# The first two tiles of an FFN layer in other PSUM banks, with their first halves around out_proj

**Profile.** How to read it: one execution, slowest core, us unless ns; L and a number is a source line. 1 busy time by engine, 2 the same in 40 slices (tenths; PEclk the granted TensorE clock), 3 DMA queues, 4 the chain that set the end, 5 groups by cost and what they waited for, 6 DMA issues and landing times.

```text
span 1534.3 us, 27008 instructions
## 1 busy us (share of the span) xinstructions
PE 1320.5 (86%) x9264; PEld 1198.3 (78%) x9264; DVE 1317.0 (86%) x1993; ACT 1202.6 (78%) x2605; POOL 1135.9 (74%) x1351
## 2 busy tenths in 40 slices
PE   7665789898988989898999989888898989898897
PEld 5244679787878888787888878788787878787797
DVE  6989998988989898898989889898989889897852
ACT  6554788888788888878888887878888887886753
POOL 4646687878878787887878788787878888777621
PEclk8575899999999999999999999999999999998999
DMA  7400100101101011110111111010111101010000
GB/s 269 144 21 25 38 30 30 43 30 39 35 23 43 31 43 37 37 36 22 37 37 37 36 37 37 22 41 32 37 37 37 37 30 37 23 44 22 30 3 16
DMA packets 39166, 63.17 MB, mean 41 GB/s; under 512 B 5248, under 2 KB 19456, under 8 KB 38928
## 3 DMA queue, kind: packets, MB, share of 16 engines
q10 hardware_dynamic: 18944, 33.83, 7.2%
q1 hardware_dynamic: 19984, 26.02, 5.3%
HBM read 55.38 MB, written 4.46 MB: 39 GB/s over the span
## 4 chain that ended last, share of the span: by engine, by line
PE 30%; DVE 29%; ACT 28%; issue 9%; POOL 2%; DMA 1%; ACTq 0%; SPq 0%; DVEq 0%; POOLq 0%
DVE S L1680 10%; PE fP L781 7%; PE fP L782 7%; DVE acc L1694 7%; ACT dA L1261 6%; PE fP L769 5%; DVE hP L1714 4%; PE sT L805 3%; ACT Rw L1454 2%; ACT hP L1341 2%; DVE fP L1749 2%; ACT delta L1364 2%; ACT Rw L1389 2%; ACT Ghi L1460 2%; PE hP L769 1%
## 5 line engine op out<-in xcount | busy, mean ns | idle before, releaser
L587 POOL TENSOR_TENSOR S<-X,Bs 128x1024 f32<-128x1024 f32 x255 | 609.0, 2388 | 168.2 <-PE sT L805 133.4
L1680 DVE TENSOR_TENSOR_SCAN S<-dA,S 128x512 f32<-128x512 f32 x512 | 620.6, 1212 | 35.5 <-ACT dA L1261 25.3
L1261 ACT ACTIVATE dA<-delta,A 128x255 f32<-128x255 f32 x1024 | 444.2, 468 | 196.7 <-DVE S L1680 196.1
L781 PE MATMUL fP<-Ghi,w_h 128*128 128x256 f32 x1736 | 438.5, 292 | 0.3 <-ACT Rw L1448 0.3
L782 PE MATMUL fP<-Glo,w_h 128*128 128x256 f32 x1736 | 418.2, 280 | 0.0
L805 PE MATMUL sT<-ident,S 128*128 128x128 f32 x2048 | 325.0, 285 | 82.1 <-DVE acc L1694 79.5
L1694 DVE SCALAR_TENSOR_TENSOR acc<-sT,CT,acc 128x512 f32<-128x512 f32 x480 | 349.0, 730 | 51.4 <-PE sT L805 51.3
L805 PEld LDWEIGHTS sT<-ident,S 128*128 128x128 f32 x2048 | 244.6, 146 | 124.9 <-DVE S L1680 63.9
L781 PEld LDWEIGHTS fP<-Ghi,w_h 128*128 128x128 f32 x1736 | 326.4, 188 | 5.1 <-ACT Rw L1448 2.9
L782 PEld LDWEIGHTS fP<-Glo,w_h 128*128 128x128 f32 x1736 | 327.0, 188 | 0.4
L657 POOL TENSOR_TENSOR Glo<-Rw,Ghi 128x1024 fp32r<-128x1024 f32 x86 | 202.8, 2365 | 75.0 <-ACT Ghi L1460 52.4
(11 more groups left out here) (271 smaller groups left out, 2241.6 us busy)
## 6 DMA issues: line engine op xcount, KB each, us to landing
Bs<-b_rows ACTq DMA_DIRECT2D x128, 256.0 KB, 3.2
xh<-in_x SPq DMA_DIRECT2D x16, 256.0 KB, 2.8
xt<-in_x SPq DMA_DIRECT2D x16, 256.0 KB, 3.1
out<-x SPq DMA_DIRECT2D x15, 256.0 KB, 2.2
Rw<-in_w SPq DMA_DIRECT2D x4, 512.0 KB, 4.2
Rw<-in_h SPq DMA_DIRECT2D x4, 512.0 KB, 5.1
delta<-in_h SPq DMA_DIRECT2D x3, 512.0 KB, 3.6
X<-in_h SPq DMA_DIRECT2D x3, 512.0 KB, 6.5
```

Of the source, the lines that this page charges most:

```text
L587: pool.tensor_tensor(s[:, :, :], X[par][:, :, :], row[:, None, :].broadcast_to([P, DT, T]), ALU.mult).then_inc(scan_pool.sem, 1)
L781: pe.matmul(dst, w[:, i, cols_], hi[:, i, :], start=(j == 0), stop=False)
L1261: a = act.activation(dA[half][:, i, 1:], delta[par][:, d, 1:], ACT.Exp, scale=A[:, d * N + n:d * N + n + 1])
L1680: a = dve.tensor_tensor_scan(pair, dA[half][:, :, :].rearrange("p d t -> p (d t)"), pair, 0.0, ALU.mult, ALU.add)
```

**Old kernel.**

- median of 3 runs (lowest, highest): 1536.96 us (1532.54, 1537.29)
- profiled execution: time, span: 1536.12 us, 1534.3 us
- busy share of the span: PE, DVE, ACT, POOL: 86%, 86%, 78%, 74%
- chain that ended last, by engine: PE 30%, DVE 29%, ACT 28%, issue 9%
- products with `Ghi` and `w_h` (L781), x1736: 438.5 us busy, 292 ns each
- products of out_proj (L769 `fP<-w_out,z`), x240: 76.5 us busy, 490 ns each
- products with `w_in` (L769 `hP<-e_sp,w_in`), x496: 122.5 us busy, 392 ns each
- idle of PE before out_proj, waiting for DVE `z` L1753: 30.3 us in 15 waits, longest 2.1 us

**Reference program.**

```python
x = x + layernorm(mamba_block(layernorm(x)))       # x: (2, 2048, 256), d_inner 512, 16 states
...
out = y @ out_proj_w.T                             # inside mamba_block, y: d_inner 512 -> 256
...
h = silu(tlin(x, w1, w1_s)) * tlin(x, w2, w2_s)    # 256 -> 1024, ternary weights, a scale per row
h = gelu(tlin(h, h1, h1_s))                        # 1024 -> 1024
h = gelu(tlin(h, h2, h2_s))                        # 1024 -> 1024, the layer of the change
y = tlin(h, w3, w3_s)                              # 1024 -> 256
x = x + layernorm(y)
```

**Change tried.** The tiles 0 and 1 of h2 leave the turn of the `fP` banks and are made in `hP[0]` and `hP[1]`, which the head of this body takes up at half step 8 (a new wait there covers the reading of tile 1 by ScalarE). Their 16 products each are split. The first eight, with rows 0 to 3 of `Ghi` and then of `Glo`, are issued at half step 3: those of tile 0 in front of out_proj's products, those of tile 1 behind them. The second eight of both tiles follow at half step 4, behind that half step's `turn`. The tiles 2 to 7 stay one in a half step, from 5 to 10. Tile 1 is thus finished in the same half step as before, tile 0 in the next one. Where the weights are not exact (`some_lo`, a branch that these inputs do not take) both tiles are made whole at half step 4.

```diff
-        USES = (["yT0", "yT1", "out"] + [f"h2_{m}" for m in range(HM)] + ["xfT", "w3"] + ...
+        USES = (["yT0", "yT1", "out"] + [f"h2_{m}" for m in range(2, HM)] + ["xfT", "w3"] + ...
...
+        def bank_h2(gp, m):
+            return hP[m] if m < 2 else ring(gp, f"h2_{m}")
...
                 if hs == 8:
                     pe.wait_ge(head_act.sem, head_act.at(h, "hn"))
                     pe.wait_ge(head_vec.sem, head_vec.at(h - 1, "delta"))
+                    if h >= 3:
+                        pe.wait_ge(end_act.sem, end_act.at(h - 3, "h2_1"))
...
+            def hidden2_first(g, m):
+                pe.wait_ge(head_vec.sem, head_vec.at(g + 2, "delta"))
+                pe.wait_ge(tail_act.sem, tail_act.at(g, "hi1_0"))
+                for k in range(HM // 2):
+                    pe.matmul(hP[m][:, 0, :], w_h2[:, k, m * P:(m + 1) * P], Ghi[:, k, :], start=(k == 0), stop=False)
+                pe.wait_ge(end_pool.sem, end_pool.at(g, "lo1_0"))
+                for k in range(HM // 2):
+                    pe.matmul(hP[m][:, 0, :], w_h2[:, k, m * P:(m + 1) * P], Glo[:, k, :], start=False, stop=False)
+
+            def hidden2_second(g, m):
+                pe.wait_ge(end_pool.sem, end_pool.at(g, "lo1_1"))
+                for k in range(HM // 2, HM):
+                    for half in (Ghi, Glo):
+                        mm = pe.matmul(hP[m][:, 0, :], w_h2[:, k, m * P:(m + 1) * P], half[:, k, :],
+                                       start=False, stop=(k == HM - 1 and half is Glo))
+                mm.then_inc(end_pe.sem, 1)
...
             def end_step(g, gp, hs, tail):
-                if 3 <= hs < 11:
+                if hs == 4:
+                    with pe.If(some_lo[0] != 0):
+                        for m in range(2):
+                            hidden2(g, gp, m, True, tail)
+                    with pe.Else():
+                        for m in range(2):
+                            hidden2_second(g, m)
+                if 5 <= hs < 11:
...
                     if tail and hs == 3:
-                        tail_step(c - 1, 1 - par, hs)
+                        if end:
+                            with pe.If(some_lo[0] != 0):
+                                tail_step(c - 1, 1 - par, hs)
+                            with pe.Else():
+                                hidden2_first(c - 2, 0)
+                                tail_step(c - 1, 1 - par, hs)
+                                hidden2_first(c - 2, 1)
+                        else:
+                            tail_step(c - 1, 1 - par, hs)
...
-                    scaled(g, end_act, end_pe, f"h2_{m}", m, ring(gp, f"h2_{m}"), c_("h2_s", m))
+                    scaled(g, end_act, end_pe, f"h2_{m}", m, bank_h2(gp, m), c_("h2_s", m))
```

More of the change, by code:

```diff
@@ L320, in slot_before @@
             return (c, n - 3) if n >= 3 else (c - 1, n - 3 + N)
-        USES = (["yT0", "yT1", "out"] + [f"h2_{m}" for m in range(HM)] + ["xfT", "w3"] + [f"a{i}" for i in range(HM // 2)]
+        USES = (["yT0", "yT1", "out"] + [f"h2_{m}" for m in range(2, HM)] + ["xfT", "w3"] + [f"a{i}" for i in range(HM // 2)]
                 + [f"b{i}" for i in B_ORDER] + [f"h1_{m}" for m in range(HM)])
@@ L921, in hidden2 @@
                     second = end_pool.sem, end_pool.at(g, "lo1_1")
-                steps, chunk, name = last_reader(g + 2, f"h2_{m}", tail=tail)
-                pe.wait_ge(steps.sem, steps.at(chunk, name))
-                split_products(ring(gp, f"h2_{m}")[:, 0, :], w_h2, slice(m * P, (m + 1) * P), Ghi, Glo, range(HM),
+                if m < 2:
+                    pe.wait_ge(head_vec.sem, head_vec.at(g + 2, "delta"))
+                else:
+                    steps, chunk, name = last_reader(g + 2, f"h2_{m}", tail=tail)
+                    pe.wait_ge(steps.sem, steps.at(chunk, name))
+                split_products(bank_h2(gp, m)[:, 0, :], w_h2, slice(m * P, (m + 1) * P), Ghi, Glo, range(HM),
                                end_piece_used, end_piece_in, g, m * (HM // 2) if stream else None, second)\
                     .then_inc(end_pe.sem, 1)
+            def hidden2_first(g, m):
+                pe.wait_ge(head_vec.sem, head_vec.at(g + 2, "delta"))
+                pe.wait_ge(tail_act.sem, tail_act.at(g, "hi1_0"))
[11 more added lines that the diff above has]
+                mm.then_inc(end_pe.sem, 1)
             def last_product(g, gp, stream, tail):
```

**After the run.** New time over old: 0.9819, so faster.

The kernel with the change takes 1508.34 us (median of 4 runs, 1507.31 to 1509.34) against 1537.12 us (median of 4, 1532.54 to 1539.01) before: a ratio of 0.9819 with a 95% interval of 0.9804 to 0.9833, 28.8 us less.

The account below looks back on a forecast made before the run. The prediction took TensorE to bound the chunk where the change acts. Moved work of 12 us and clock gain of 11 us made 23 us, taken down to 20, giving 1517 us, range 1502 to 1534.

Parts of the forecast that it names:

- The moved work: Eight products of tile 0 fill TensorE's idle wait for `z` before out_proj: 0.9 us in each of 14 chunks, 12 us.
- The clock: At out_proj the granted clock probably no longer falls: 1.7 us a chunk, about half counted, 11 us in 14 chunks.
- VectorE as the limit: VectorE, full from 854 to 858 and waiting 0.45 us at a later gather, leaves about half the clock's 1.7 us.
- for what later stages swallow: Deduction from the summed gain of the whole kernel for later stages: 23 us taken down to 20 us.
- The way to a slower time: Clock still falls, tile 0 reaches ScalarE 0.6 us later, delaying decay factors and scan 14 times: 1545 us; slower, chance 0.10.

**Why the prediction was right, and where it was off.**

The forecast was faster, 1517 us in a range of 1502 to 1534; the kernel takes 1508.34 us, 28.8 us less than before. The main cause of the gain is that the 2.07 us in which TensorE waited for `z` ahead of out_proj now hold eight products that it has to make anyway. This works in two ways of nearly the same size. TensorE's work behind out_proj is shorter by those eight products: a chunk takes 0.94 us less where the clock holds, 12.2 us in 13 chunks, counted from the start of one `z` to the next. And the granted clock no longer falls to 0.50 at out_proj, whose 16 products take 3.72 instead of 5.41 us; the falls there had cost 15.4 us in the same chunks, of which 5.1 us came back as falls at other places. Two runs show that it is this stretch, and not the banks or the new order by themselves: with tile 0's first half put behind out_proj, and all else as changed, the kernel took 1536.39 us, a ratio of 0.9999 to before; with eight products of no use put into the stretch of the kernel before, it took 1526.86 us.

- **The moved work: eight products, about 0.9 us a chunk, 12 us in all.** Right in size: 0.94 us a chunk where the clock fell in neither kernel. Their inputs were there in time, as forecast, and out_proj starts as soon behind `z` as before. Some 0.2 us of the 0.94 come from the other banks and the new order: with tile 0's first half behind out_proj, the chunks in which the clock held were shorter by that much than such chunks before.
- **The clock: likelier than not to hold, 1.7 us a chunk, half of it lost because VectorE is full; 11 us.** The mechanism was right, and the sum nearly so (15.4 less 5.1 us), but both factors were wrong. A fall at out_proj cost 1.53 us of the chunk's period (88.96 against 87.43 us), so nine tenths of the 1.7 us had been on the path, not half. The half came from one wait of 0.45 us at a gather; before, VectorE's gathers, which read what TensorE has transposed, waited five times for TensorE in most chunks with a fall, 3.8 us in all, and 2.4 us in the three chunks without one. And the fall did not happen in all 14 chunks: in 3 of the 13 periods before the clock had held at out_proj. What the prediction left out altogether is that falls come at other places: with the stretch filled, three chunks have one about 35 us behind `z`, where before had none.
- **VectorE as the limit.** It came later than the prediction had it. VectorE waited at its gathers for TensorE in sum 51.3 us before and 14.9 us after; most of that room was used. It sets the pace of the first 20 us behind `z` only now: with eight more products in front of out_proj the kernel took 1509.88 us, no faster, and its VectorE ran at the same distances behind `z`.
- **20 us rather than 23 "for what later stages swallow".** This deduction was wrong in size. In the 13 periods the two terms gave 22.6 us net of the falls that came elsewhere, and the end of the last chunk 2.8 us more: some 25 us in the two profiled executions, where the prediction had added up 23. The rest of the 28.8 us isn't shown to come from the change: 1.4 us lie ahead of the first chunk with it, and the two medians are 2 us further apart than the two profiled executions.
- **The way to a slower time: the clock falls all the same, and tile 0, finished a half step later, holds up ScalarE by 0.6 us, 1545 us.** Its condition did not occur in the changed kernel: tile 0 reaches ScalarE 7.47 us behind `z`, 1.25 us sooner than before, since out_proj ends sooner. And where the condition was made, it cost nothing: with the first half behind out_proj the clock did fall and the tile reached ScalarE 10.11 us behind `z`, 1.39 us later than before, and the kernel took 1536.39 us, the time of before.

On falls of this kind the Trainium skill, in "TensorE: Matmul & The Clock Gate", section "HAM oscillation — how this bites in real kernels", says that a product loop whose array idles between bursts can be put back to the low clock burst after burst and then pays for it each time. The trace agrees: in 11 of the 14 bodies with an end out_proj took 5.4 us before, much of it at the low clock. It differs in the length of the wait: the loop in that section of the Trainium skill waits about 3 to 5 us, and here 2.07 us went before a fall in these 11 bodies and before none in the other three.

**What to carry to other kernels.**

A wait of the matrix engine can cost more than its own length: where the clock falls behind it, the products that follow pay too (1.5 us here, behind a wait of 2.1 us). Price the two apart, by comparing chunks of one trace in which the clock fell with chunks in which it held. Count a fall only where another engine waits for the matrix engine: here the clock was low about 50 us behind `z`, too, and after the change for longer, in periods that were among the shortest. Work that is needed anyway and has its inputs early was the better filling here (28.8 us, against 9.4 us with products of no use); but count the waits of the next engine first, since they are what can be won: here VectorE's fell from 51 to 15 us, and moving still more work brought nothing. And read the sum of these waits over a chunk, not one of them. After a fall is cured, look for new ones elsewhere in the period before crediting the whole cure.

**What the runs showed of the hardware.**

- With only four products of 0.12 us each put ahead of out_proj, and 1.60 us of the wait left, the clock held at out_proj in all 14 bodies with an end; with the wait of 2.07 us it fell in 11 of the 14.
- The clock fell in one chunk and held in the next with the same work behind it. In the changed kernel the stretch from 28 to 36 us behind `z` has the same busy times of TensorE in two neighbouring chunks, to 0.01 us in three windows; in the first the clock held, in the second it fell (the number behind the busy times of the five engines is the granted clock):

```profile
251.65:254.65 3.00, 3.00 (x18) 2.64 (x17) 2.96 (x8) 2.99 (x8) 0.91 (x1) 1.00 0.12 41
254.65:257.65 3.00, 2.18 (x15) 1.64 (x13) 3.00 (x5) 3.00 (x7) 3.00 (x2) 1.00 0.17 55
257.65:259.65 2.00, 1.16 (x10) 1.16 (x11) 0.36 (x1) 1.97 (x6) 2.00 (x2) 1.00 0.00 0
338.26:341.26 3.00, 3.00 (x18) 2.64 (x17) 2.96 (x8) 2.99 (x8) 0.92 (x1) 1.00 0.13 25
341.26:344.26 3.00, 2.17 (x15) 1.63 (x13) 3.00 (x5) 3.00 (x7) 3.00 (x2) 1.00 0.29 68
344.26:346.26 2.00, 1.17 (x6) 1.17 (x7) 0.35 (x1) 1.97 (x6) 2.00 (x2) 0.75 0.00 0
346.26:348.26 2.00, 2.00 (x11) 2.00 (x11) 1.93 (x5) 0.82 (x3) 1.31 (x2) 0.50 0.00 0
```

- Why filling one stretch lets the clock fall at another, where it did not fall before, was not settled: a fall about 35 us behind `z` came in 3 of 13 chunks of the changed kernel, and in 7 of 13 with eight useless products in the stretch of the kernel before; with the stretch empty there was none in 13, neither before nor with tile 0's first half put behind out_proj.
